# Moving the preparation of an expert bias and of three quantised weights from stage 1 of an eight-stage kernel into stage 2

## What was changed

The two parts of `fold_weights` that make `b1x` and quantise the three weights become functions of their own. VectorE runs them behind flights 0, 1 and 2 of stage 2. The raw bias no longer lies in `x_res` but in a part of the arenas that is free in stage 2; so it is cleared by VectorE at the start of stage 2, and SyncE loads it then. TensorE's nine transpositions of the quantised weights and VectorE's three copies of them leave the preparation at the head of stage 2 for its last flight. The wait of SyncE for `W["q"]` ahead of chunk 10 goes.

```diff
-        wq4_raw = Late((NCH - 6) * CH)
+        fold_space = quarters(BASE + 4 * CH)
+        qt = [fold_space[0].take(3 * 128) for _ in range(2)]
...
+        bias_raw = fold_space[3].take(E1 * HID + 128)
+        raw_g = fold_space[3].take(3 * 128)
...
 def prologue_loads(act):
-            for k in range(3):
-                load(bias_raw[32 * k:32 * k + 1, 0:E1 * HID], a["b1"].rearrange("(o e) i -> o (e i)", o=1), "w")
-                load(bias_raw[32 * k:32 * k + 1, E1 * HID:], a["cols"][:, COL["bof1"]:COL["bof1"] + 1].rearrange("p o -> o p"), "w", True)
...
 def prologue_dve(dve):
-            dve.memset(bias_raw, 0.0)
...
 def fold_weights(dve):
                 link(dve.tensor_scalar(w2[:, k, :], w2[:, k, :], c_("in_w"), None, ALU.mult))
 
+        def fold_expert_bias(dve):
...
+            dve.wait_ge(W["bias_in"], 96)
             link(dve.tensor_copy(b1x[:], bias_raw))
             link(dve.tensor_tensor(bias_raw[32:64, :], bias_raw[32:64, :], b1x[32:64, :], ALU.subtract))
...
-            for k in range(3):
+        def quantise_weights(dve, parts):
...
+            for k in parts:
                 w = q_all[k]
...
 def l0x_sp(sp):
-                    if 4 * i + u == NCH - 6:
-                        sp.wait_ge(W["q"], 3)
...
 def l0f_prep_pe(pe):
-            pe.wait_ge(W["q"], 3)
-            for k in range(3):
-                for t in range(3):
-                    last = pe.transpose(P[1][1 + k][:, t * 128:(t + 1) * 128], q_all[k][:, t * 128:(t + 1) * 128], eye)
...
 def l0f_prep_dve(dve):
-            dve.tensor_copy(wgu[:, 0, :], P[1][1][:, 0:FF2])
-            dve.tensor_copy(wgu[:, 1, :], P[1][2][:, 0:FF2])
-            dve.tensor_copy(wdq[:], rows(P[1][3][:, 0:384], 3))
...
 def l0f_pe(pe):
                     last.then_inc(s1["y"], 1)
+                    if i == STEPS4 - 1 and u < 3:
+                        pe.wait_ge(W["q"], u + 1)
+                        for t in range(3):
+                            last = pe.transpose(PA[u][:, t * 128:(t + 1) * 128], q_all[u][:, t * 128:(t + 1) * 128], eye)
+                        last.then_inc(W["q_turned"], 1)
...
 def l0f_dve(dve):
             ln_shift(dve, s1, 0, four)
+            dve.memset(bias_raw, 0.0).then_inc(W["zeros"], 1)
             l0f_prep_dve(dve)
...
+                    if i == STEPS4 - 1 and u < 3:
+                        dve.wait_ge(W["q_turned"], u + 1)
+                        if u < 2:
+                            dve.tensor_copy(wgu[:, u, :], PA[u][:, 0:FF2])
+                        else:
+                            dve.tensor_copy(wdq[:], rows(PA[u][:, 0:384], 3))
+                if i == 0:
+                    fold_expert_bias(dve)
+                elif i < 3:
+                    quantise_weights(dve, ((), (0, 1), (2,))[i])
...
 def l0f_sp(sp):
             after(sp, s0)
+            sp.wait_ge(W["zeros"], 2)
+            for k in range(3):
+                sp.dma_start(bias_raw[32 * k:32 * k + 1, 0:E1 * HID], a["b1"].rearrange("(o e) i -> o (e i)", o=1)).then_inc(W["bias_in"], 16)
+                sp.dma_start(bias_raw[32 * k:32 * k + 1, E1 * HID:], a["cols"][:, COL["bof1"]:COL["bof1"] + 1].rearrange("p o -> o p"),
+                             allow_slow_non_contiguous=True).then_inc(W["bias_in"], 16)
```

More of the change, by code:

```diff
@@ L391, in build @@
         W = sems("prep")
[L393 to L399, removed]
-        wq4_raw = Late((NCH - 6) * CH)
         L0X_WORDS = BASE + 7 * CH
         spare = quarters(L0X_WORDS)
-        raw_g = spare[3].take(3 * 128)
-        raw_u = spare[3].take(3 * 128)
-        raw_d = spare[3].take(24 * QB)
+        fold_space = quarters(BASE + 4 * CH)
+        qt = [fold_space[0].take(3 * 128) for _ in range(2)]
+        q_am = fold_space[0].take(32)
+        q_sc = fold_space[0].take(32)
+        q_rs = fold_space[0].take(32)
+        bias_raw = fold_space[3].take(E1 * HID + 128)
+        raw_g = fold_space[3].take(3 * 128)
+        raw_u = fold_space[3].take(3 * 128)
+        raw_d = fold_space[3].take(24 * QB)
         q_all = [raw_g, raw_u, raw_d]
[L409 to L412, removed]
         bf_w = [spare[0].take(HID) for _ in range(2)]
@@ L453, in prologue_loads @@
             load(raw_d[:, 0:FF2], a["wd"], "w")
-        b1a = wq4_raw
-        bias_raw = b1a.take(E1 * HID + 128)
         def prologue_act(act):
@@ L505, in fold_weights, with link @@
                 link(dve.tensor_scalar(w2[:, k, :], w2[:, k, :], c_("in_w"), None, ALU.mult))
+        def fold_expert_bias(dve):
+            def link(ins):
+                dve_steps[0] += 1
+                ins.then_inc(W["dvestep"], 1)
+                dve.wait_ge(W["dvestep"], dve_steps[0])
+            dve.wait_ge(W["bias_in"], 96)
             link(dve.tensor_copy(b1x[:], bias_raw))
@@ L756, in l0f_prep_pe @@
             pe.wait_ge(W["w"], loads["w"])
-            pe.matmul(P[1][0][:, 0:1], w1[:, 3, :], c_("bv1"), start=True, stop=True)
-            pe.wait_ge(W["q"], 3)
-            for k in range(3):
-                for t in range(3):
-                    last = pe.transpose(P[1][1 + k][:, t * 128:(t + 1) * 128], q_all[k][:, t * 128:(t + 1) * 128], eye)
-            last.then_inc(W["turned"], 1)
+            pe.matmul(P[1][0][:, 0:1], w1[:, 3, :], c_("bv1"), start=True, stop=True).then_inc(W["turned"], 1)
             pe.matmul(rows(P[0][2][:], 4), ones, rowc[:, 0:4, :], start=True, stop=True)
```

## The program it belongs to

```python
x = x + tanh(g_xattn[0]) * L0_xattn(ctx, ctx, layernorm(x))    # stage 1: linear attention with prefix sums
x = x + tanh(g_ffn[0])   * L0_ffn(layernorm(x))                # stage 2: W_exp, butterfly, gelu, butterfly, W_con
...
x = x + tanh(g_ffn[1])   * L1_ffn(x, ..., W1, b1, Wo, bo, ...) # stage 4: experts, h = gelu(x @ W1[e] + b1[e])
...
x = x + tanh(g_ffn[2])   * L2_ffn(layernorm(x), w_gate, w_up, w_down)  # stage 6

def fp4_quant_dequant(x):          # stage 6: applied to w_gate, w_up, w_down, in blocks of 16
    xb = x.reshape(shape[:-1] + (shape[-1] // BLOCK, BLOCK))
    scale = jnp.maximum(jnp.max(jnp.abs(xb), axis=-1, keepdims=True) / 6.0, 1e-12)
    idx = jnp.searchsorted(_MID, jnp.abs(xb / scale))
    return (_GRID[idx] * jnp.sign(xb / scale) * scale).reshape(shape)
```

## Where the time went without the edit

| what | value |
|---|---|
| median of 3 runs | 3085.09 us |
| the profiled execution's own time | 3095.04 us |
| its span in the trace | 3093.2 us |
| busy: TensorE, VectorE, ScalarE, GpSimd | 2194.1, 1782.0, 1294.1, 1079.6 us |
| stage 1 ends (last write of `x_res` by L738 on VectorE) | 236.6 us |
| GpSimd ends its copy of `wup` (L585), the last of the butterfly | 192.55 us |
| nine transpositions of the quantised weights, L762, TensorE | 2.16 us together |
| one flight of stage 2 on the chain of waits: L797, L804, TensorE | 13.74 and 14.29 us |

### One profiled run, no edit

How to read it: one execution, slowest core, us unless ns; L and a number is a source line. 1 busy time by engine, 2 the same in 40 slices (tenths; PEclk the granted TensorE clock), 3 DMA queues, 4 the chain that set the end, 5 groups by cost and what they waited for, 6 DMA issues and landing times.

```text
span 3093.2 us, 41105 instructions
## 1 busy us (share of the span) xinstructions
PE 2194.1 (71%) x13697; PEld 1380.8 (45%) x13719; DVE 1782.0 (58%) x4656; ACT 1294.1 (42%) x2533; POOL 1079.6 (35%) x1152
## 2 busy tenths in 40 slices
PE   3368988888843885788888886666677776415994
PEld 2246644544432654444444443444434443313662
DVE  4873377777631444454646456787787787331434
ACT  2255544444432332556565654222344444312441
POOL 8842222322256664010000001222233322575563
PEclk9689999999956998899999998777899998557997
DMA  6229300000001112000000006990000001112335
GB/s 186 94 70 189 48 15 10 10 18 10 1 29 41 38 41 91 16 1 14 1 14 1 1 1 99 204 147 1 14 8 15 8 15 39 45 52 60 83 81 190
DMA packets 213972, 154.50 MB, mean 50 GB/s; under 512 B 31523, under 2 KB 189928, under 8 KB 213763
## 3 DMA queue, kind: packets, MB, share of 16 engines
q1 hardware_dynamic: 181696, 103.71, 16.7%
q0 software_dynamic: 15456, 35.36, 3.4%
q10 hardware_dynamic: 16614, 12.80, 1.4%
HBM read 66.14 MB, written 86.45 MB: 49 GB/s over the span
## 4 chain that ended last, share of the span: by engine, by line
PE 40%; DVE 22%; POOL 11%; ACT 9%; issue 6%; DMA 4%; SPq 1%; POOLq 0%; ACTq 0%; DVEq 0%
PE ps L2241 4%; POOL disp L2197 4%; DVE arena L1094 4%; DVE arena L1087 3%; ACT arena L357 3%; PE ps L1511 3%; PE ps L1512 3%; DVE arena L954 3%; POOL arena L1071 2%; PE ps L1980 2%; PE ps L2261 2%; PE ps L804 2%; PE ps L1489 2%; PE ps L797 2%; PE ps L1500 2%
## 5 line engine op out<-in xcount | busy, mean ns | idle before, releaser
L357 ACT ACTIVATE arena<-x_res,shift,rs 128x128 f32<-128x128 f32 x512 | 201.6, 483 | 189.7 <-DVE shift L350 140.2
L339 POOL TENSOR_SCALAR rs<-mv 128x8 f32<-128x8 f32 x32 | 7.8, 245 | 608.5 <-DVE mv L307 608.3
L1094 DVE TENSOR_REDUCE arena<-arena 128x8 f32<-128x512 f32 x256 | 162.8, 677 | 93.4 <-ACT arena L1046 73.6
L1071 POOL TENSOR_TENSOR arena<-arena 128x512 f32<-128x512 f32 x64 | 90.8, 1419 | 329.9 <-DVE arena L1097 329.9
L370 PE MATMUL ps<-cst,arena 128*128 128x128 f32 x448 | 83.0, 343 | 146.6 <-ACT arena L357 111.6
L2050 POOL TENSOR_TENSOR arena<-arena 128x256 f32<-128x256 f32 x128 | 82.2, 662 | 255.5 <-DVE arena L1097 255.5
L2204 POOL DMA_INDIRECT ydst<-arena x136 | 132.1, 972 | 108.8 <-DVE arena L2423 86.5
L961 PE MATMUL ps<-arena 128*32 128x64 f32 x4096 | 110.8, 235 | 74.2 <-POOL arena L2050 70.0
L2197 POOL DMA_INDIRECT disp<-arena x128 | 125.2, 978 | 76.1 <-issue 38.7
L980 PE MATMUL ps<-arena 128*128 128x512 f32 x256 | 143.9, 645 | 11.0 <-DVE arena L1087 11.0
L2432 DVE TENSOR_TENSOR arena<-ps,arena 128x512 f32<-128x512 f32 x68 | 47.0, 692 | 180.2 <-ACT arena L2318 180.2
(11 more groups left out here) (358 smaller groups left out, 6128.3 us busy)
## 6 DMA issues: line engine op xcount, KB each, us to landing
disp<-blank SPq DMA_DIRECT2D x6, 8450.0 KB, 90.3
arena<-disp SPq DMA_DIRECT2D x204, 65.0 KB, 1.9
arena<-ctxT SPq DMA_DIRECT2D x48, 256.0 KB
arena<-ydst SPq DMA_DIRECT2D x32, 256.0 KB, 5.2
arena<-in_upw POOLq DMA_DIRECT2D x9, 512.0 KB, 4.0
arena<-in_dnw POOLq DMA_DIRECT2D x9, 512.0 KB, 4.7
x_res<-in_x SPq DMA_DIRECT2D x16, 256.0 KB, 8.1
arena<-in_ctx SPq DMA_DIRECT2D x16, 256.0 KB, 5.6
```

The costliest lines, as they stand in the source:

```text
L357: last = act.activation((into or tile_of)(fl, u, t), fl.xs(i, u)[:, t * 128:(t + 1) * 128], ACT.Identity, bias=shift[:, u, t:t + 1], scale ...
L1071: eng.tensor_tensor(p3, p3, reciprocals(u, b).unsqueeze(2).to_broadcast([128, HP, S]), ALU.mult)\
L1094: dve.tensor_reduce(sums(u, b), prob[u][buf].rearrange("p (h k) -> p h k", h=HP), AX, ALU.add).then_inc(bs["sum"], 1)
```

## Timing with the edit

New time over old: 0.9914, so faster.

The kernel after takes 3059.35 us, the median of 5 runs (3056.41 to 3066.38), beside 3086.16 us for the kernel before (5 runs, 3084.32 to 3091.53). The ratio is 0.9914 with a 95% interval of 0.99 to 0.9928, that is 26.8 us less, with some 22 to 31 us in the interval. The profiled execution has a span of 3064.6 us beside 3093.2 us, 28.6 us less.

A forecast was written before the change was run, and what follows sets the result against it. The prediction took stage 1's wait on VectorE as serial and stage 2 as bound by TensorE. It summed -37.4 + 5.0 + 1.5 + 1.0 to about -30 us, gave 1 us more for tight places: 3056 us, range 3046 to 3068.

The forecast's parts named there:

- All 37.4 us leave the path: First flight of stage 1: splitting and quantising are a serial wait with TensorE and ScalarE idle; removal gives -37.4 us.
- Stage 2 takes the work in VectorE's idle time: Stage 2, TensorE-bound: 16.6, 13.9 and 6.9 us behind flights 0, 1 and 2 fit while VectorE idles.
- The microsecond allowed for tight places: Flight 1 of stage 2: 1 us more added to the sum for tight places.
- GpSimd's butterfly takes back +4.5 us in flight 2 and +0.5 us in flight 3: Stage 1: flight 2 moves under the butterfly, which slows VectorE, +4.5 us; about +0.5 us for flight 3.
- GpSimd's butterfly does not become the limit: Stage 1, ending near 199.3 us: the butterfly ended before that already and should end some microseconds sooner.
- The clearing adds 1.9 us to the head of stage 2: Head of stage 2: clearing the bias, free in the prologue, lies on the path, +1.9 us.
- 0.4 us for the copies: Head of stage 2: the copies that leave it take about 0.4 us off the clearing's cost.
- The nine transpositions add 1.0 us at the last flight: Stage 2, among TensorE's last products: 2.16 us before, about 1 us at the higher clock there, +1.0 us.
- The way to the other side: Stage 2: held-back norm and GpSimd make flights wait, 37.4 us return, 3093 us; no chance of its own given.

## Looking back

### Why the prediction was right

The main cause: the splitting of the bias and the quantising stood alone in stage 1, 37.4 us in which TensorE and ScalarE did nothing, because VectorE's program had them ahead of the statistics that both waited for. In stage 2, which TensorE bounds, the same work costs almost nothing. With the work left out of the kernel before and everything else where it was, stage 1 ended at 205.6 us instead of 236.6 and the kernel took 31.6 us less than before; with it left out of the kernel after, the flights of stage 2 took 123.7 us, no less than the 123.3 us with it. The measured change is 26.8 us by the medians (3086.16 to 3059.35) and 28.6 us by the spans; 3056 us had been forecast, 3.4 us too low, of which 1.1 us are the later median of the kernel before (3086.16 beside 3085.09).

The forecast change of 28.9 us meets the 29.0 us by which stage 2 ends sooner better than its terms do, and that part is luck: 0.8 us more left flight 0 than forecast, the butterfly took back 1.7 us more and the head of stage 2 0.5 us more, and the flights of stage 2 took 1.5 us less.

Point by point:

- All 37.4 us leave the path: shown. Flight 0 ends 38.2 us sooner; behind the moved work its end took 17.8 us instead of 18.5.
- Stage 2 takes the work in VectorE's idle time: right, at a cost of about 0.2 us (the transpositions ahead of the last flight took 2.08 us with it and 1.91 us without; the first products of stage 2, ahead of all the moved work, hide this in the totals, as they took 14.21 us with it and 14.81 us without). The work also shrank on the move, from 16.6 to 12.6 us for the splitting and from 20.8 to 12.8 us for the quantising, as GpSimd does nothing beside it there; the forecast had carried the long durations over. With the quantising alone put back beside the butterfly, in other buffers than before, it took 21.5 us, so the place in SBUF is not the reason. The microsecond allowed for tight places was not needed: TensorE never waits in flight 1. How near the edge this is, ten casts added ahead of the splitting, 13.2 us, showed: TensorE lost 8.3 us in waits and stretched transpositions, so about 5 us of room are left there, whatever VectorE's idle total of some 70 us suggests. The chain that bites is statistics, GpSimd's reciprocal root, GpSimd's row additions, write of the chunk, next transposition.
- GpSimd's butterfly takes back +4.5 us in flight 2 and +0.5 us in flight 3: the mechanism was right, the sum too small. The term that was mis-sized is this 5.0 us; 6.7 us came back. The end of flight 2 alone, which the forecast priced, grew by 4.9 us. Its start grew by 0.9 us, which had been left out. Flight 1, put at nothing, grew by 2.3 us: +3.1 us at its start, where GpSimd now worked 14.1 of 15.6 us behind VectorE's first operation and before 10.2 of 13.0 us, and -0.7 us at its end. Flight 3 did not grow but shrank by 1.5 us: its first products begin 4.2 us behind the end of flight 2 instead of 5.7 us, since flight 2's longer end let ScalarE finish the norm for flight 3 before it (3.8 us ahead of that end; in the kernel before 1.1 us behind it). With the 38.2 us of flight 0 this makes the 31.45 us by which stage 1 ends sooner (32.4 us were forecast). With the butterfly's arithmetic nearly gone, flights 1 and 2 took 34.4 and 34.6 us instead of 40.4 and 41.8.
- GpSimd's butterfly does not become the limit: right. It ends at 181.3 us, 11.2 us sooner than before; some microseconds had been forecast. The bias splitting had been holding it up: with only the quantising put back in stage 1 it ended at 181.7 us.
- The clearing adds 1.9 us to the head of stage 2, less 0.4 us for the copies: the head grew by 2.0 us. With the clearing moved behind VectorE's preparation, 2.2 us came back (12.86 to 10.65 us), so it is the cause. The 0.4 us for the copies came too (1.60 to 1.16 us between TensorE's last two products of the preparation and its first transposition), but the forecast left out that these two products take 1.22 us at the half clock (granted 0.50) instead of 0.70 us at the full one (granted 1.00), which takes it back.
- The nine transpositions add 1.0 us at the last flight: right, the chain has them with 0.33 us for each three, 1.0 us together. The flights as a whole grew by only 0.5 us, since the first products of stage 2 ran 0.7 us faster this time (14.21 us at a granted clock of 0.98, beside 14.89 us at 0.93). In four variants of the kernel after they took 14.1 to 14.8 us, so this 0.7 us is no sure gain of the change; why the granted clock differs there was not tried.
- The way to the other side, all of the work coming back in stage 2, is ruled out: with the work left out of stage 2 its flights were no shorter.

By which rule the overlap costs time can be read from which operations stretch: at 128x512 those with both inputs in SBUF took 1246 to 1260 ns beside the butterfly and 687 to 742 ns without, tensor-scalar ones 885 to 947 and 422 to 426 ns, those with one input in PSUM 675 and 682 ns. This agrees with the Trainium skill, page "SBUF — State Buffer", section "Who interferes with whom": VectorE and GpSimd contend where VectorE has two SBUF inputs or runs in a two-port mode, and not where it has at most one SBUF input outside those modes. It counts tensor_scalar among the operations that can run in a two-port mode; that these did is not shown otherwise than by their stretching. The same section calls the shared ports an exclusive lock, which whoever issues first holds for the whole instruction. GpSimd's 2.91 us for an operation of 0.84 us, ended 0.7 us behind a subtraction of VectorE that was running when it began, agrees with it.

### What to carry to other kernels

Work that one engine does alone between two dependent steps is worth its full length; move it to where another engine is the bound, and price what slides under a neighbour by the rows that show the neighbour busy, for every piece that slides and not for its end alone. Room for moved work is set by the next thing that waits behind it on the same engine and not by the engine's idle total: here about 5 us more than the 12.6 us of splitting fitted into a flight of 30 us. Clear a buffer where its engine is already waiting: 1.87 us that were free in the prologue cost 2.2 us at the head of a stage. And look at what follows work that is taken from TensorE: the same two products of its preparation took 0.70 us in both kernels that have the nine transpositions ahead of them, and 1.22 us in all six that don't.

### What the runs showed of the hardware that had not been expected

- GpSimd's arithmetic stretches VectorE's small operations too: operations of 128x1 elements took up to 1.37 us beside it and 0.16 us without. Leaving 16 of 18 butterfly stages out ended stage 1 26.7 us sooner (205.18 to 178.50 us), about as much as the whole change brought, though the butterfly ends 24 us ahead of stage 2 in the kernel after and 44 us ahead in the kernel before.
- Contention runs both ways and depends on length: a short GpSimd operation (0.84 us) became 2.91 us beside one long subtraction of VectorE over 2176 elements on 32 partitions, while beside the quantising's short operations it rose only to 1.04 us; the butterfly ended 11 us later for 16.6 us of splitting, and only 0.4 us later for 21.5 us of quantising.
